# A six-part two-layer decoder on eight cores: one block, causal heads in 32-row strips, experts by token

**Profiler page.** The page is one execution under the profiler, slowest core; times in us unless marked ns, Lnnn a source line. Parts: engine busy times, 40 slices in busy tenths (PEclk is TensorE's granted clock), DMA queues, the critical chain, the costliest instruction groups (busy, mean ns, idle before and its releaser), DMA issues. The chain is left out here.

```text
span 180.3 us, 2673 instructions; the slowest of 8 cores (175.5 to 180.3 us)
## 1 busy us (share of the span) xinstructions
PE 126.6 (70%) x1020; PEld 87.8 (49%) x1020; DVE 106.7 (59%) x284; ACT 64.3 (36%) x102; POOL 37.8 (21%) x71
## 2 busy tenths in 40 slices
PE   7599998847093839473919896999418798529980
PEld 2276454434060308363719674898315453219960
DVE  0119985276599666899442586802566973242982
ACT  2013968996802232203101700242404666401100
POOL 5018975011300487400043000000100000010001
PEclk9879999996555597867585899699957999956998
DMA  7699999700000000000000000000000000000000
GB/s 120 213 347 300 304 331 301 271 4 0 2 0 0 0 0 4 2 0 0 0 0 2 4 0 0 0 0 4 0 4 0 0 4 0 0 0 4 0 2 29
DMA packets 3405, 10.13 MB, mean 56 GB/s; under 512 B 640, under 2 KB 1472, under 8 KB 2752
## 3 DMA queue, kind: packets, MB, share of 16 engines
q1 hardware_dynamic: 3104, 9.44, 16.4%
q10 hardware_dynamic: 288, 0.52, 1.6%
HBM read 9.83 MB, written 0.13 MB: 55 GB/s over the span
## 5 line engine op out<-in xcount | busy, mean ns | idle before, releaser
L155 POOL TENSOR_SCALAR RS<-AG 128x1 f32<-128x1 f32 x7 | 1.5, 221 | 107.8 <-DVE AG L145 107.8
L687 POOL TENSOR_TENSOR PR<-PR 128x256 f32<-128x256 f32 (+1 forms) x10 | 10.9, 1093 | 14.5 <-DVE PR L852 13.2
L581 ACT ACTIVATE PR<-PS,EARLY 128x1024 f32<-128x1024 f32 x12 | 12.7, 1119 | 2.9 <-PE PS L385 2.9
L1372 DVE TENSOR_REDUCE x_NM<-PS 128x4 f32<-128x1024 f32 x8 | 9.7, 1221 | 3.2 <-PE PS L1229 3.2
L1337 ACT ACTIVATE x_PR<-PS 128x512 f32<-128x512 f32 x16 | 8.7, 594 | 2.5 <-PE PS L1239 2.0
L1300 PE MATMUL PS<-x_XT,GU 128*128 128x128 f32 x64 | 9.2, 309 | 0.5 <-ACT x_XT L1350 0.5
L1300 PEld LDWEIGHTS PS<-x_XT,GU 128*128 128x128 f32 x64 | 8.9, 223 | 0.9 <-ACT x_XT L1350 0.9
L385 PE MATMUL PS<-QM,QK 32*128 32x512 f32 x48 | 9.0, 636 | 0.4 <-ACT PR L581 0.4
L727 POOL TENSOR_SCALAR_AFFINE_SELECT PR<-PR 128x1024 f32<-128x1024 f32 x8 | 8.6, 1093 | 1.8 <-ACT PR L581 1.8
L987 PE MATMUL PS<-c_KT,c_QM 128*128 128x256 f32 x32 | 8.2, 379 | 0.0
L1220 PE MATMUL PS<-IDB,QS 128*128 128x128 bf16 x32 | 3.6, 254 | 6.0 <-DVE QS L176 5.7
(11 more groups left out here) (267 smaller groups left out, 303.9 us busy)
## 6 DMA issues: line engine op xcount, KB each, us to landing
GU<-in_GU SPq DMA_DIRECT2D x1, 2048.0 KB, 16.8
RAW<-in_gate SPq DMA_DIRECT2D x1, 1024.0 KB, 9.8
RAW<-in_up SPq DMA_DIRECT2D x1, 1024.0 KB, 12.5
RAW<-in_down SPq DMA_DIRECT2D x1, 1024.0 KB, 15.7
DN<-in_DN SPq DMA_DIRECT2D x1, 1024.0 KB, 17.0
CST<-in_const SPq DMA_DIRECT2D x1, 528.5 KB, 17.1
XT<-in_xT ACTq DMA_DIRECT2D x1, 256.0 KB, 3.5
Wk<-in_Wk ACTq DMA_DIRECT2D x1, 256.0 KB, 5.2
```

Source lines behind the costliest of these rows:

```text
L581: nc.scalar.activation(PR[:, s, :, :, :].rearrange("p g i q -> p (g i q)"), bank(M, 2 * (s % 3), 2), ACT.Exp, bias=bias, scale=0.125).then ...
L687: nc_eng.tensor_tensor(halves(dst, first, size, h)[which], lo, hi, op).then_inc(done, 1)
L1372: nc.vector.tensor_reduce(NM[:, n // 2 * 2 * GX + n % 2:(n // 2 + 1) * 2 * GX:2], bank(M, 2 * (n % 2), 2).rearrange("p (g k) -> p g k", g=GX),
```

**Old kernel.**

- time, 3 runs: 179.72, 181.17, 181.38 us (median 181.17)
- profiled execution: span of the slowest core (core 7): 180.3 us (its own device time is not listed apart from these)
- spans of the 8 cores: 175.5 to 180.3 us
- mean granted TensorE clock, core 7: 0.825
- busy: PE, PEld, DVE, ACT, POOL: 126.6, 87.8, 106.7, 64.3, 37.8 us

**Task.**

```python
x = ln(x + L0_attn(x))       # 32 heads of 8, scores tanh(q) tanh(k), decay, causal softmax, sigmoid gate
x = ln(x + L0_xattn(ctx, x)) # graph: top 76 of 256 similarities of ctx, (A + A.T) / 2, (1-g) x + g A
x = ln(x + L0_ffn(x))        # Hadamard turn, 8-bit activations, ternary weights, silu(gate) * up, 1024 wide
x = ln(x + L1_attn(x))       # 16 heads of 16, keys and values from a 64-wide latent, causal softmax
x = ln(x + L1_xattn(x, ctx)) # 32 query heads of 8, 8 key/value heads, keys = values = ctx, full softmax
x = ln(x + L1_ffn(x))        # 8 experts, the 2 best by softmax, width 128, silu(gate) * up, down
```

**Modification.**

- All stages now sit in one block, each engine runs through them in order, and buffers of earlier stages are reused.
- At the start of the first layer's feed-forward, tokens are permuted so that a core's own tokens come first (a permuting matmul in place of the transposition), and two more matmuls keep a permuted copy for the residual.
- `causal`: every head of 16 features gets a strip of 32 partitions, with a constant 1 in the strip's first key row; the negated maximum is put in the query's first row by a transposition and an addition. Products take 32 rows. The denominators come out of the same weighing product by a column of ones. The front works token tile by token tile.
- GpSimd clears the padded buffers and rounds the context during the first layer; VectorE did both during `causal`.
- Cross attention: two-part maxima (three before); queries are split quarter by quarter, two quarters on VectorE and two on GpSimd.
- Experts: tokens on partitions in the hidden layer, 8 products of 512 columns for gate and up, hidden values weighted on VectorE, turned, and accumulated over all experts in one bank. The inputs are centred but not scaled; the root is applied inside the tanh and in the weights.

The core of the diff:

```diff
+HEAD_ROWS = [128 * (h // 4) + 32 * (h % 4) + 1 + d for h in range(HA) for d in range(DA)]
...
+        mixing, attention, cross = layer0(M), causal(M), cross_attention(M)
+        final = experts(M)
...
+            def _(pe):
+                mixing.tensor(pe)
+                attention.tensor(pe)
+                cross.tensor(pe)
+                final.tensor(pe)
...
+        def turn_tokens(a):
+            perm = M.CST[:, C_PERM + a * P:C_PERM + (a + 1) * P]
+            pe.wait_ge(x_done, a + 1)
+            pe.wait_ge(ld_c, 16)
+            for c in range(CH):
+                last = nc.tensor.matmul(xbank(a)[:, c * P:(c + 1) * P], M.X[:, a, c * P:(c + 1) * P], perm,
+                                        start=True, stop=True)
...
+        def reorder(a):
+            perm = M.CST[:, C_PERM + a * P:C_PERM + (a + 1) * P]
+            nc.tensor.matmul(bank(M, 4 + a)[:, 0:D], perm, M.X[:, a, :], start=True, stop=True).then_inc(xr, 1)
...
+        nc.gpsimd.tensor_copy(M.IDB[:, :], M.IDF).then_inc(M.prepared, 1)
+        nc.gpsimd.memset(M.CS[:, :, :, :, :].rearrange("p k h s d -> p (k h s d)").bitcast(F32), 0.0).then_inc(M.cleared, 1)
+        nc.gpsimd.memset(M.VM[:, :, :, :].rearrange("p k h w -> p (k h w)"), 0.0).then_inc(M.cleared, 1)
+        nc.gpsimd.memset(M.NMP[:, :, :].rearrange("p c m -> p (c m)"), 0.0).then_inc(M.cleared, 1)
+        nc.gpsimd.memset(M.VX[:, :, :, :].rearrange("p k h w -> p (k h w)"), 0.0).then_inc(M.cleared, 1)
+        nc.gpsimd.memset(M.KX[:, :, :, :].rearrange("p h j t -> p (h j t)").bitcast(F32), 0.0).then_inc(M.cleared, 1)
+        nc.gpsimd.memset(M.QS[:, :, :, :].rearrange("p h s d -> p (h s d)").bitcast(F32), 0.0).then_inc(M.cleared, 1)
...
+        link(pool, t, nc.gpsimd.tensor_copy(slot(0), ctx))
+        nc.gpsimd.tensor_copy(slot(3), slot(0))
+        nc.gpsimd.tensor_copy(slot(5), slot(0))
+        link(pool, t, nc.gpsimd.tensor_tensor(CR[:, :, :], ctx, slot(0), ALU.subtract))
+        link(pool, t, nc.gpsimd.tensor_copy(slot(1), CR[:, :, :]))
+        nc.gpsimd.tensor_copy(slot(4), slot(1))
+        nc.gpsimd.tensor_tensor(slot(2), CR[:, :, :], slot(1), ALU.subtract).then_inc(M.context, 1)
...
-            def second_pass(n):
-                o, g = n // G0, n % G0
-                out = bank(M, n % 4)
-                if n >= 4:
-                    pe.wait_ge(ex, n - 3)
-                for i in range(IA):
-                    head = o * (G0 * IA) + g * IA + i
-                    pick = M.ROWS[:, head, :]
-                    nc.tensor.matmul(out[:, i * P:(i + 1) * P], pick, MT[:, :], start=i == 0, stop=False)
-                    nc.tensor.matmul(out[:, S + i * HALF:S + (i + 1) * HALF], pick, MT[:, HALF:P], start=False, stop=False)
-                mask = M.MKQ[:, :].rearrange("p (a q) -> p a q", a=1).broadcast_to([P, IA, HALF])
-                nc.tensor.matmul(out[:, 0:S].rearrange("p (i q) -> p i q", i=IA)[:, :, 0:HALF], M.IDB[:, :], mask,
-                                 start=False, stop=False)
-                nc.tensor.matmul(out[:, S:S + P], M.IDB[:, :], mask, start=False, stop=False)
-                nc.tensor.matmul(out[:, 0:S], KT[:, o, 0:P], QM[:, g, :, o, :], start=False, stop=False)
-                nc.tensor.matmul(out[:, S:S + P], KT[:, o, P:S], QM[:, g, :, o, HALF:P], start=False, stop=True).then_inc(sc, 1)
...
+        def turn(i):
+            pe.wait_ge(M.tokens, i + 1)
+            for c in range(CH):
+                last = nc.tensor.transpose(bank(M, 2)[:, i * S + c * P:i * S + (c + 1) * P], M.X[:, i, c * P:(c + 1) * P], M.IDF)
...
+            for g in range(GROUPS):
+                at = g * P + i * HALF
+                mine = i * P + i * HALF
+                for c in range(CH):
+                    last = nc.tensor.matmul(bank(M, 1)[:, at:at + HALF], M.WQ[:, c, g * P:(g + 1) * P],
...
+                last = nc.tensor.matmul(bank(M, FIRST[j])[:, g * S:(g + 1) * S], QT[32 * j:32 * j + 32, g, :],
+                                        KT[32 * j:32 * j + 32, g, :], start=False, stop=g == 1)
+        last.then_inc(mx, 1)
...
+        def turn_maxima(pair):
+            for g in (2 * pair, 2 * pair + 1):
+                last = nc.tensor.transpose(bank(M, 1)[:, g * P:(g + 1) * P], M.NMP[:, g, :], M.IDF)
...
+        def second_pass(pair, j, at):
+            out = bank(M, at)
+            rows = slice(32 * j, 32 * j + 32)
+            for kt in range(TPS):
+                mask, n = (M.MKQ[:, P:P + HALF], HALF) if kt else (M.MKQ[:, 0:P], P)
+                nc.tensor.matmul(out[:, kt * S:kt * S + 2 * n], M.IDB[:, :],
+                                 mask.rearrange("p (a q) -> p a q", a=1).broadcast_to([P, 2, n]), start=kt == 0, stop=False)
+            for g in range(2):
+                k = KT[rows, 2 * pair + g, :]
+                q = Q2[rows, 2 * pair + g, :]
+                nc.tensor.matmul(out[:, g * P:(g + 1) * P], k[:, 0:P], q, start=False, stop=False)
+                last = nc.tensor.matmul(out[:, S + g * HALF:S + (g + 1) * HALF], k[:, P:S], q[:, HALF:P],
+                                        start=False, stop=g == 1)
+            last.then_inc(sc, 1)
+        def weigh(pair, j0):
...
+        def weigh(pair, j0):
+            for g in range(2):
+                head0 = (2 * pair + g) * HPC
+                for kt in range(TPS):
+                    for j in (j0, j0 + 1):
+                        p = PR[:, pair * HPC + j, :]
+                        p = p[:, S + g * HALF:S + (g + 1) * HALF] if kt else p[:, g * P:(g + 1) * P]
+                        last = nc.tensor.matmul(bank(M, pair)[32 * j:32 * j + 32, g * P + kt * HALF:(g + 1) * P],
+                                                M.VM[:, kt, head0 + j, :], p,
...
+                    act.wait_ge(k_ps, 2 * half + 2)
+                    nc.scalar.activation(KT[:, 2 * half:2 * half + 2, 0:P],
+                                         bank(M, 4 + half).rearrange("p (g t) -> p g t", g=2)[:, :, 0:P], ACT.Identity,
+                                         bias=M.HEAD).then_inc(k_act, 1)
...
+        def maxima(pair, j, first, n):
+            dve.wait_ge(mx, n)
+            out = M.NMP[:, 2 * pair:2 * pair + 2, :].rearrange("p g (j r) -> p j g r", r=32)[:, j:j + 2, :, 0]
+            nc.vector.tensor_reduce(out, bank(M, first, 2).rearrange("p (j g k) -> p j g k", j=2, g=2), AX.X, ALU.max,
+                                    negate=True).then_inc(mx_read, 1)
+        def shift(pair):
+            dve.wait_ge(mT, pair + 1)
+            both = slice(2 * pair, 2 * pair + 2)
+            nc.vector.tensor_tensor(Q2[:, both, :], bank(M, 1)[:, 2 * pair * P:2 * (pair + 1) * P].rearrange("p (g q) -> p g q", g=2),
+                                    QT[:, both, :], ALU.add).then_inc(q2_sb, 1)
...
+        link(eng, t, nc_eng.tensor_scalar(XP[:, heads, :].rearrange("p (g k) d -> p k g d", k=2),
+                                          YA[:, 0, j * PH * DX:(j + 1) * PH * DX].rearrange("p (k g d) -> p k g d", k=2, d=DX),
+                                          AG[:, 0, 0:1], RS[:, 0:1], ALU.subtract, ALU.mult))
+        link(eng, t, nc_eng.tensor_copy(QS[:, heads, 0:3, :], over(x, 3)))
+        link(eng, t, nc_eng.tensor_tensor(rest, x, QS[:, heads, 0, :], ALU.subtract))
+        link(eng, t, nc_eng.tensor_copy(QS[:, heads, 3:5, :], over(rest, 2)))
+        return nc_eng.tensor_tensor(QS[:, heads, 5, :], rest, QS[:, heads, 3, :], ALU.subtract)
...
+        for j in (2, 3):
+            queries(pool, nc.gpsimd, t, j).then_inc(qs_pool, 1)
...
+        for j in (0, 1):
+            queries(dve, nc.vector, t, j).then_inc(qs_dve, 1)
...
+                parts = [QS[:, hs, len(Q_SLOTS), part] for part in range(2)]
+                link(dve, t, nc.vector.tensor_copy(parts[0], NM[:, hs]))
+                nc.vector.tensor_tensor(parts[1], NM[:, hs], parts[0], ALU.subtract).then_inc(ns, 1)
...
+        warm_up(M, 5, 5)
...
+        def gate_up(b):
+            for c in range(CH):
+                last = nc.tensor.matmul(bank(M, 2 + b), XT[:, c, :], M.GU[:, c, 4 * FI * b:4 * FI * (b + 1)],
+                                        start=c == 0, stop=c == CH - 1)
+            last.then_inc(gu, 1)
+        def turn_hidden(b):
+            pe.wait_ge(hh, b + 1)
+            if b >= 2:
+                pe.wait_ge(hT_sb, b - 1)
+            for k in range(2):
+                last = nc.tensor.transpose(bank(M, 6 + b % 2)[:, k * P:(k + 1) * P], HH[:, 2 * b + k, :], M.IDF)
+            last.then_inc(hT, 1)
+        def down_products(b):
+            pe.wait_ge(hT_sb, b + 1)
+            for e in (2 * b, 2 * b + 1):
+                last = nc.tensor.matmul(bank(M, 1)[:, 0:D], HT[:, e, :], M.DN[:, e, :], start=e == 0, stop=e == NE - 1)
+            last.then_inc(down, 1)
...
+        nc.vector.tensor_scalar(YC[:, 0, :], Y[:, 0, :], AG[0][:, 0, 0:1], None, ALU.subtract).then_inc(x_done, 1)
...
+        def hidden(b):
+            dve.wait_ge(tanhd, b + 1)
```

(182 more changed lines are left out.)

2029 lines of the change are left out of this document (981 added, 1048 removed).

**Predicted.** No single bound: a chain of short stages, mostly ended by TensorE or its hand-over. 181.2 - 11.5 (causal) - 2 (cross attention) - 3.5 (experts) + 2 (token reordering, lower clock) = 166.2 us, between 160 and 173.

**After the run.** The kernel now needs 4.9% more time.

| | before | changed |
|---|---|---|
| time, 5 runs each | 179.72 to 181.88 us, median 181.17 | 188.74 to 190.16 us, median 190.11 |
| ratio, 95% interval | | 1.049 (1.045 to 1.054): slower |
| profiled execution: its own time; span of its slowest core | span 180.3 us (core 7) | 188.74 us; span 186.9 us (core 4) |
| spans of the 8 cores | 175.5 to 180.3 us | 177.2 to 186.9 us |

What follows compares the result with a forecast made beforehand.

Steps and rivals of the forecast that it cites:

- causal second pass: Causal attention: without the matmuls that put the maxima in, and run in strips, it saves 2.5 of 9.5 us.
- the price of a column in 32-row products: Causal first pass: overlapping 32-row strips cost 0.37 ns a column instead of 1.0, so 8,192 columns take 3 us plus masks.
- The forecast's other side: Three reasons, in causal and cross attention, each eating its gain, for ending at 183 us; slower had chance 0.03.
- other two reasons: TensorE falls to the lower clock in the causal stage's waits; GpSimd's late query quarters hold up cross attention; towards 183 us.
- the late query quarters: Cross attention: quarters prepared late by GpSimd hold it up and eat its 2 us gain; part of the 183 us case.
- The front: Start of causal attention: first token tile started early and eight masked query copies gone, 2.5 us saved.
- Weighing: Causal attention: half of it goes with the separate product for the denominators, 2 us saved.
- First pass and maxima: Causal attention: overlapping strips save 3.5 of 8.2 us; maxima by two transposes and an addition save 1 of 3.0 us.
- Cross attention: Before its first product: the first query quarter is enough and GpSimd prepares two quarters, 2 us saved.
- Experts: One closing addition instead of four, root off the chain, eight wide products for 32, less turning hidden values: 3.5 us saved.
- The first layer: Reordering of tokens there adds up to 1 us.
- The clock: A more idle TensorE may be granted a lower clock at places: 1 us added.

**Why the prediction was wrong.**

Forecast were 166.2 us, a gain of 15 us; measured were 190.1 us, a loss of 8.9 us (1.049 times, 1.045 to 1.054). The main cause is the causal second pass. The forecast let it shrink by 2.5 us because products of 32 rows overlap; it takes 18.6 to 19.7 us on all eight cores, at a mean granted clock of 0.53 to 0.57, where the kernel before took 9.7 us at 1.00 on three cores and 11.3 us at 0.85 on five. That is the step that failed. (The forecast read the pass before as the 9.5 us from 113.0 to 122.5; on that core it lasts to 124.4 us, with half of the weighing in it.)

**What was misread.** The forecast took the price of a column in 32-row products, 0.37 ns, from the first layer's scores, where neighbouring products lie in different strips. The new second pass has 8 steps; in each, the four products of two heads follow each other in one strip, and then masks over all 128 rows come before the next step's, so that no two strips ever work together. The first pass was written with the strips alternating, the second was not; the diff showed it. The forecast's other side named just this ("products in 32-row strips behind full-height mask matmuls don't overlap"), as one of three reasons for 183 us, and "slower" had a chance of 3%. Of its other two reasons, the late query quarters held nothing up (cross attention 20.4 us before, 20.3 to 21.0 us now), and in the second pass the clock fell where TensorE hardly waits. The Trainium skill has a row on this in "TensorE: Matmul & The Clock Gate", in the table "Why this matters for your kernels": a single product of 32 rows takes as long as one of 128, and the gain is the concurrency of tiles. By that rule, the trace agrees: 0.77 us for the starts of a step's products with 32 rows, 0.72 us with 128.

**What the runs showed.** With the same products over 128 rows, zeros in three quarters of them, the pass took 9.8 us at a clock of 1.00 and the median core 175.6 us, against 182.4 to 183.7 us for the changed kernel on two chips (dies on which no core's mean clock was below 0.76); in executions where that held for both dies the kernel took 180.7 us, against 188.7 to 190.2 us for the changed one. With the strips woven, and the masks gathered ahead, the pass took 7.0 us on the three cores that came to it with the full clock behind them, which is what the forecast had counted on for the pass alone, and 10.0 to 10.1 us on the five others; the median core took 168.8 us, but the whole kernel 180.5 to 183.7 us, no less than before. With only the masks gathered ahead the pass took 11.9 to 14.9 us.

**The two parts of the loss in the pass.** A change between 128 and 32 rows costs about 0.1 us more at the full clock, and a step is 1.30 us against 1.07 us with 128 rows. Over 8 steps that would be 9.8 + 8 x 0.23 = 11.6 us, an estimate. The rest of the 19 us, about 7 us, is the granted clock, at which a step takes 2.33 us: it fell to the lower level 1.3 to 2.7 us after the pass began, on all eight cores, and stayed there for 20.5 us or more, though TensorE is busy in 18.85 of 18.90 us. "TensorEngine Tiling (Array Packing)" of the Trainium skill says under Key Properties that a change of tiling mode drains the engine. The trace agrees in the gaps of 0.26 to 0.27 us where 0.17 to 0.18 us stand without a change.

**Why the clock fell stays open in part.** The changes of mode alone don't explain it: with six in place of 16, the masks gathered ahead, the clock fell within the pass on all eight cores, for 6.8 to 30.7 us. The order counts: with six changes and the strips woven it fell on five cores of eight, for 6.8 us. The rows count: with 128 it fell within the pass on none of 16 cores in two runs. But the woven pass held the full clock only where the front before it had run at the full clock, so what came before counts there too, and how the chip weighs all this was not measured. Woven strips together with the wide queries were not tried.

**The front** was to give 2.5 us. It takes 6.4 us on the three cores that reach it at the full clock, and 12.8 to 13.0 us at 0.50 on the five that don't; before it took 7.1 to 8.6 us at 0.61 to 0.76. At equal clock nothing was gained: time by clock is 6.4 to 6.5 us now (6.4 x 1.00, 13.0 x 0.50) and 5.1 to 5.4 us before (8.4 x 0.61, 7.1 x 0.76), an estimate. The 16 query products of 64 columns are dear for what they do: eight of them took 3.5 us at the low clock, and eight of 128 columns took 3.6 us. With one go of 8 wide ones the stretch took 8.7 to 9.4 us from a low start and 5.2 us at the full clock. This is the second cause, and since the slowest core sets the time it counts in full. With both stretches mended (128 rows, wide queries) the median core came to 167.4 us, 10 us below before (177.4 us on that chip), and in the one execution in which no core's mean clock was below 0.76 the kernel took 175.7 us, against 179.7 to 181.6 us for the kernel before; so the rest of the change does gain.

**Weighing** was to give 2 us; that step failed too. From the last product of the second pass to the projected sum it now takes 7.2 to 9.2 us at a clock of 0.50 to 0.80, and 6.1 us at 1.00 in the kernel with 128 rows, against 4.4 us at 1.00 before. The column of ones puts a head's denominators into a row beside its sums, so each half is now turned, divided and turned back before it is projected; the forecast put this at nothing. The last half with 128 rows, core 5:

```profile
114.29 0.38 PE L1182 MATMUL PS<-EARLY,RAW 128*128 128x128 f32 x2
114.71 0.21 DVE L1296 RECIPROCAL c_RD<-PS 128x8 f32<-128x8 f32 x1 [1.10 <-PE PS L1182]
114.95 0.29 DVE L1297 TENSOR_TENSOR W<-PS,c_RD 128x128 f32<-128x128 f32 x1
115.30 0.33 PE L1187 MATMUL PS<-EARLY,W 128*128 128x128 f32 x1 [0.62 <-DVE W L1297]
115.67 0.27 ACT L1241 COPY RAW<-PS 128x128 f32<-128x128 f32 x1 [1.96 <-PE PS L1187]
115.98 0.70 PE L1191 MATMUL PS<-WO,RAW 128*128 128x256 f32 x2 [0.35 <-ACT RAW L1241]
```

Second pass and weighing together were to give 4.5 us. At the full clock they took 9.7 + 4.4 = 14.1 us before, 9.8 + 6.1 = 15.9 us with 128 rows, and 7.0 + 6.5 = 13.5 us woven, a gain of 0.6 us.

**First pass and maxima** were to give 3.5 and 1 us: right in sum, 11.0 us became 6.2 us at the full clock and 7.5 to 8.0 us on the other cores.

**Cross attention** was to give 2 us before its first product: right, 6.9 us became 5.0 us, and the rest is unchanged.

**Experts** were to give 3.5 us: turned input, products and end took 24.2 us before, with the clock at 0.87 in the products. With the products at 0.88 they took 23.3 us in the changed kernel (core 3), 0.9 us less; it was 21.7 us where the clock was 1.00 and 24.6 us where it was 0.78. So at equal clock most of that gain is missing.

**The first layer** was to cost 1 us and got shorter by 1.0 to 1.7 us in its feed-forward; a few copies left VectorE there, but that was not tried alone. (Ahead of it 2.2 to 2.8 us seem to be gained from the slowest core before to cores 4 and 1, but that is mostly a spread between cores: the feed-forward starts at 46.5 to 49.8 us in the kernel before, at 46.2 to 49.3 us in the changed one.)

**The clock** was given 1 us, for a TensorE that is more idle. In the second pass it fell where TensorE was fullest, so there the reason was wrong as well as the size, about 7 us; and the front of the five slow cores ran at 0.50 throughout, where before it ran at 0.61 to 0.76.

**What to carry to other kernels.**

Narrow strips pay only if neighbouring instructions lie in different strips; look at the innermost loop of each pass, and at any full-height matmul between two strips' products. Put such masks ahead in one go, or keep full rows with zeros. A price per column belongs to the order it was measured in. Turning a result back and forth to save a product costs hand-overs between engines; count them. And a full PE row in the profile didn't keep the granted clock up here: read PEclk beside it, and compare two kernels' stretches only at like clocks.

**What the runs showed of the hardware.**

- The granted clock fell from 1.00 to 0.50 and stayed there for 20.5 us in a stretch where the trace has TensorE busy in 19.20 of 19.20 us, with 32-row products in one strip; the same products with 128 rows held 1.00. With neighbouring products in different strips it held 1.00 on three cores and fell to 0.50 for 6.8 us on five.
- A float32 product of 64 columns with a stationary operand of its own costs what one of 128 costs: eight took 3.51 us at the clock of 0.50 and 1.90 us at 1.00, eight of 128 columns 3.62 and 1.95 us.
- On two chips the records showed a third granted level, 0.81, in some stretches; with it the 128-row pass took 11.6 us for 9.8. It came in pairs of cores: 0 and 1 alone in two of the six traces, 2 and 3 alone in one, while the other pair of the die showed only 1.00 and 0.50.
